# A transformer block in eight phases: the first stack copied head by head, and half of u for three token tiles ahead of the last AV

### Which function is being tuned?

```python
# x: (8, 1024, 256) f32; D = 256
x = x + 0.5 * ffn(layernorm(x))       # 16 heads of 16
x = x + attn(layernorm(x))            # 8 heads, no softmax: linear
x = x + 0.5 * ffn(layernorm(x))

def ffn(x):
    q, k, v = split16(x @ Wq), split16(x @ Wk), split16(x @ Wv)
    a = softmax(q @ k.T / sqrt(256))          # 1024 x 1024 for each head
    z = merge(a @ v)
    z = l2norm(l2norm(z @ Wo) @ Wff)
    return gelu(z, approximate=False)
```

### What does the change do?

The first stack alone is issued in another order. Head 0 is copied in two sides: eight half-size copies of side 0 as soon as the first two splits are there, and eight of side 1 after all four. Then SyncE issues head 1 and four terms of head 2, and GpSimd the last 12 copies (four of head 2, all of head 3), where it had 18. Each of the first four tiles waits for its own head. In the last phase a new step `u0` multiplies the first half of `o_T` for token tiles 0, 1 and 2 into their ring slots, placed between the AVs of the last two groups; `u` then adds only the second half there.

```diff
-    BY_POOL = 18
+    FIRST_BY_POOL = 2 * len(TERMS) + 4
...
         "TAIL": {
+            "u0": (4, 4.1, 4.2),
             "u": (7.9, 8.9, 14.5, 30.4, 31.7, 51.3, 53.3, 67.3),
...
+        begun = ("u0",) + step[1:]
+        if step[0] == "u" and part == 0 and begun in SLOT:
+            SLOT[step] = (SLOT[begun][0], None)
+            held[SLOT[begun][0]] = step
...
+        def wait_first(engine, c):
+            by_pool = min(len(TERMS), max(0, (c + 1) * len(TERMS) - FIRST_BY_POOL))
+            by_sp = 2 * len(TERMS) if c == 0 else len(TERMS) - by_pool
+            if by_sp:
+                engine.wait_ge(first_stacked[c], 16 * by_sp)
+            if by_pool:
+                engine.wait_ge(first_by_pool[c], 16 * by_pool)
...
+        def first_head_side(queue, side):
+            for t, term in enumerate(TERMS):
+                queue.dma_start(stack[0][FD * t:FD * (t + 1), side, 0, :],
+                                parts[0:FD, 3 * side + term[side], :]).then_inc(first_stacked[0], 16)
+
+        def first_stack(queue, first, last, done):
+            for c in range(1, HQ):
+                for t, (kp, qp) in enumerate(TERMS):
...
+                        queue.dma_start(stack[0][FD * t:FD * (t + 1), :, c, :],
+                                        parts[FD * 2 * c:FD * (2 * c + 1), kp:qp + 4:3 + qp - kp, :]
+                                        ).then_inc(done[c], 16)
...
+                    if (p, q) == (0, 0):
+                        for i in range(2):
+                            sp.wait_ge(*split_done(("qk", 0, i)))
+                        first_head_side(sp, 0)
                     wait_splits(sp, p, q // 2)
...
-                        stack_quarter(sp, 0, last=HQ * len(TERMS) - BY_POOL)
+                        first_head_side(sp, 1)
+                        first_stack(sp, 0, FIRST_BY_POOL, first_stacked)
...
-                    stack_quarter(nc.gpsimd, 0, first=HQ * len(TERMS) - BY_POOL, done=[stacked_by_pool])
+                    first_stack(nc.gpsimd, FIRST_BY_POOL, HQ * len(TERMS), first_by_pool)
...
-                    if i % QT == 0:
+                    if p == 0 and i < HQ:
+                        wait_first(pe, i)
+                    elif i % QT == 0:
                         pe.wait_ge(stacked[q % 2], stack_count(p, q))
-                    if (p, i) == (0, 0):
-                        pe.wait_ge(stacked_by_pool, 16 * BY_POOL)
...
+                elif kind == "u0":
+                    pe.wait_ge(*read_out("z", p, 0))
+                    for k in range(2):
+                        mm_cols(ps[:, k, 0:D], zT[:, 0, i * P:(i + 1) * P], wow[:, 0, k * D:(k + 1) * D],
+                                start=True, stop=False)
                 elif kind == "u":
...
-                    for h in range(HALVES):
+                    for h in range(1 if ("u0", p, i) in SLOT else 0, HALVES):
```

More of the change, by code:

```diff
@@ L145, in build_macaron @@
     SP_STEPS = ("load_xp", "load_xr", "stack1", "stack2", "stack3", "stack0", "store")
-    PSUM_STEPS = ("tile", "u", "gram", "xt2", "T", "VK", "G", "H", "y", "xt", "qk", "v", "weights")
+    PSUM_STEPS = ("tile", "u0", "u", "gram", "xt2", "T", "VK", "G", "H", "y", "xt", "qk", "v", "weights")
     PARTS = {"u": 2, "qk": 2, "v": 2, "y": 2, "gram": 4, "T": 3, "VK": 2, "G": 2, "H": 3}
@@ L218, in nth @@
         return RANK[engine][kind, p, i]
-    SLOT, held = {}, {}
+    SLOT, held, taken = {}, {}, 0
     for step, part in ORDER["pe"]:
-        if step[0] in PSUM_STEPS and part == 0:
-            n = len(SLOT) % SLOTS
+        begun = ("u0",) + step[1:]
+        if step[0] == "u" and part == 0 and begun in SLOT:
+            SLOT[step] = (SLOT[begun][0], None)
+            held[SLOT[begun][0]] = step
+        elif step[0] in PSUM_STEPS and part == 0:
+            n = taken % SLOTS
             SLOT[step] = (n, held.get(n))
             held[n] = step
+            taken += 1
     FIRST_SPLITS = [("qk", 0, 1), ("qk", 0, 2), ("qk", 0, 3)]
@@ L334, in build_macaron @@
         stacked = [sem(f"stacked{i}") for i in range(2)]
-        stacked_by_pool = sem("stacked_by_pool")
+        first_stacked = [sem(f"first_stacked{c}") for c in range(HQ - 1)]
+        first_by_pool = {c: sem(f"first_by_pool{c}") for c in (2, 3)}
         const_ready = sem("const_ready")
@@ L399, in stack_count @@
         def stack_count(p, quarter):
-            return ((QUARTERS * p + quarter) // 2 + 1) * STACK - (0 if quarter % 2 else 16 * BY_POOL)
+            return ((QUARTERS * p + quarter) // 2 + quarter % 2) * STACK
+        def wait_first(engine, c):
[5 more added lines that the diff above has]
+                engine.wait_ge(first_by_pool[c], 16 * by_pool)
         def norm_parts(p):
@@ L423, in split, with stack_quarter @@
             engine.wait_ge(done, at + 4)
-        def stack_quarter(queue, q, first=0, last=HQ * len(TERMS), done=stacked):
+        def stack_quarter(queue, q):
             for c in range(HQ):
                 for t, (kp, qp) in enumerate(TERMS):
+                    rows = FD * (2 * c + q % 2)
+                    queue.dma_start(stack[q % 2][FD * t:FD * (t + 1), :, c, :],
+                                    parts[rows:rows + FD, kp:qp + 4:3 + qp - kp, :]
+                                    ).then_inc(stacked[q % 2], 16)
+        def first_head_side(queue, side):
[5 more added lines that the diff above has]
+                for t, (kp, qp) in enumerate(TERMS):
                     if first <= c * len(TERMS) + t < last:
[L429 to L432, removed]
+                        queue.dma_start(stack[0][FD * t:FD * (t + 1), :, c, :],
+                                        parts[FD * 2 * c:FD * (2 * c + 1), kp:qp + 4:3 + qp - kp, :]
+                                        ).then_inc(done[c], 16)
         def wait_splits(engine, p, half):
@@ L526, in _ @@
                     if (p, i) == (0, 4):
-                        pool.wait_ge(stacked_by_pool, 16 * BY_POOL)
+                        for c in range(HQ):
+                            wait_first(pool, c)
                     pool.wait_ge(qk_act, staged((kind, p, i)))
@@ L530, in _ @@
                         q = (p, 0) if half else (p - 1, 2)
-                        for k in range(2):
+                        for k in range(1 if q == (0, 0) else 0, 2):
                             pool.wait_ge(stacked[k], stack_count(q[0], q[1] + k))
```

### What did one profiled run look like?

One profiled execution on the slowest core, in us unless ns is written; L12 is line 12 of the kernel. 1 busy time (PEld: TensorE's weight loads), 2 busy tenths in 40 slices (PEclk: granted clock), 3 DMA queues, 4 the chain that ended last, 5 costly groups with the idle time before them and its releaser, 6 DMA issues.

```text
span 2878.3 us, 87462 instructions
## 1 busy us (share of the span) xinstructions
PE 2668.9 (93%) x35680; PEld 1073.0 (37%) x35680; DVE 2668.2 (93%) x5390; ACT 2713.5 (94%) x5031; POOL 865.7 (30%) x1389
## 2 busy tenths in 40 slices
PE   5899999999999999999999999999989899998987
PEld 2233443434434344344443443333323333333422
DVE  4999898998989989899899999999999999999997
ACT  3999999999999999999999999999999999999997
POOL 2324204333143331432424313132331313233111
PEclk8999999999999999999999999999999999999999
DMA  5231242323422334123341243422324342232440
GB/s 125 51 81 29 52 104 50 72 44 60 105 38 53 75 60 102 31 53 84 60 96 32 52 92 60 93 59 56 81 44 101 60 98 54 56 80 45 86 89 16
DMA packets 151363, 192.90 MB, mean 67 GB/s; under 512 B 34001, under 2 KB 85713, under 8 KB 150962
## 3 DMA queue, kind: packets, MB, share of 16 engines
q1 hardware_dynamic: 150386, 186.13, 31.6%
q0 software_dynamic: 576, 1.18, 0.3%
HBM read 36.18 MB, written 16.78 MB: 18 GB/s over the span
## 4 chain that ended last, share of the span: by engine, by line
PE 35%; ACT 31%; DVE 26%; issue 6%; POOL 1%; SPq 1%; DMA 0%; DVEq 0%; ACTq 0%; POOLq 0%
ACT exp_ring L593 25%; DVE exp_ring L678 21%; PE ring L784 12%; PE ring L838 10%; PE o_acc L849 10%; PE ring L889 2%; ACT w_xn L604 2%; ACT xn_T L612 1%; DVE bn_stats L718 1%; ACT kq_stage L627 1%; DVE w_xn L695 1%; ACT ring L599 1%; DVE v_now L751 1%; ACT L604 1%; SPq L430 1%
## 5 line engine op out<-in xcount | busy, mean ns | idle before, releaser
L678 DVE TENSOR_SCALAR_CACHE_REDUCE exp_ring<-ring 128x1024 f32<-128x1024 f32 x2048 | 2410.0, 1214 | 117.9 <-PE ring L838 109.5
L593 ACT ACTIVATE exp_ring<-exp_ring,neg_max 128x1024 f32<-128x1024 f32 x2048 | 2333.0, 1143 | 89.8 <-DVE exp_ring L678 87.2
L838 PE MATMUL ring<-kq_stack 128*32 128x512 bf16 x16384 | 1175.2, 383 | 124.3 <-DVE exp_ring L678 81.7
L849 PE MATMUL o_acc<-exp_ring,v_scaled 128*32 128x512 f32 x8192 | 1080.1, 600 | 34.7 <-POOL v_scaled L546 25.1
L838 PEld LDWEIGHTS ring<-kq_stack 128*32 128x32 bf16 x16384 | 406.7, 96 | 1038.4 <-DVE exp_ring L678 417.9
L546 POOL TENSOR_TENSOR v_scaled<-v_now,exp_rsums 128x64 f32<-128x64 f32 x512 | 150.1, 293 | 1764.3 <-DVE exp_rsums L688 1746.5
L593 ACT ACTIVATION_READ_ACCUMULATOR exp_ring<-exp_ring,neg_max 128x1 f32 x2048 | 387.9, 189 | 0.0
L849 PEld LDWEIGHTS o_acc<-exp_ring,v_scaled 128*32 128x32 f32 x8192 | 252.7, 111 | 253.9 <-POOL v_scaled L546 43.8
L784 PE MATMUL ring<-ffn_wo_wowff,o_T 128*32 128x256 f32 x4096 | 244.1, 380 | 15.4 <-DVE o_T L685 14.1
L784 PE MATMUL ring<-xn_T,ffn_wqkv 128*32 128x512 f32 x2048 | 249.0, 607 | 8.0 <-DVE exp_ring L678 6.7
L784 PEld LDWEIGHTS ring<-ffn_wo_wowff,o_T 128*32 128x32 f32 x4096 | 133.1, 110 | 125.1 <-DVE exp_ring L678 26.1
(11 more groups left out here) (99 smaller groups left out, 1249.2 us busy)
## 6 DMA issues: line engine op xcount, KB each, us to landing
kq_stack<-kq_parts SPq DMA_DIRECT2D x2030, 64.0 KB, 2.4
x_post<-in_L_attn_x SPq DMA_DIRECT2D x8, 1024.0 KB, 8.6
x_slots<-x_post SPq DMA_DIRECT2D x8, 1024.0 KB, 5.4
x_prep<-x_slots SPq DMA_DIRECT2D x8, 1024.0 KB, 8.7
x_post<-x_slots SPq DMA_DIRECT2D x8, 1024.0 KB, 5.8
x_prep<-in_L_attn_x SPq DMA_DIRECT2D x7, 1024.0 KB, 9.1
out<-x_post SPq DMA_DIRECT2D x7, 1024.0 KB, 5.7
kq_stack<-kq_parts POOLq DMA_DIRECT2D x18, 64.0 KB, 4.6
```

What stands on the lines that cost most here:

```text
L593: nc.scalar.activation(e, e, ACT.Exp, bias=negmax[:, i % NM:i % NM + 1], scale=-1.0, accum_out=sums[:, g % EG, c:c + 1]).then_inc(exp_done, 1)
L678: nc.vector.tensor_scalar(E[:, (g % EG) * HQ + c, :].rearrange("p (b n) -> p b n", b=NB), ps, -1.0, None, ALU.mult, ALU.min, accum_out=neg ...
L838: last = mm(ps[k:k + COLS, n, :], kq[:, 0, c, j * P + k:j * P + k + COLS], kq[:, 1, c, n * BANK:(n + 1) * BANK], start=True, stop=True)
L849: last = mm(O[32 * c:32 * c + 32, n, :], vsc[a][:, g % EG, c, :], E[:, (g % EG) * HQ + c, n * BANK:(n + 1) * BANK], start=(a == 0 and j == ...
```

### How fast was the old version?

| | |
|---|---|
| median of 3 runs | 2878.8 us (2876.04 to 2882.07) |
| profiled execution | 2880.11 us, span 2878.3 us |
| busy PE / DVE / ACT / POOL | 2668.9 / 2668.2 / 2713.5 / 865.7 us |
| mean granted TensorE clock | 0.984 of full |
| score pass of VectorE, L678 | 2048 of 1214 ns |
| exponential of ScalarE, L593 | 2048 of 1143 ns |
| the kernel's first score matmul | 49.31 us |
| its first score pass on VectorE | 50.40 us, after 18.74 us idle |

### Faster or slower?

Run time stayed within half a per cent, down by 0.18%.

| | before | after |
|---|---|---|
| median of 15 runs | 2879.5 us (2875.59 to 2882.24) | 2874.73 us (2871.01 to 2875.78) |
| span of the profiled execution | 2878.3 us | 2872.9 us |
| busy PE / DVE / ACT | 2668.9 / 2668.2 / 2713.5 us | 2670.2 / 2667.4 / 2713.4 us |

The time fell by 4.8 us; the ratio is 0.9982, with a 95% interval of 0.9975 to 0.9989. The busy time of the engines is the same within 2 us, so it was idle time at the two ends that went.

What follows compares the result with a forecast made beforehand. The first stack alone holds the start; then VectorE and ScalarE limit, and TensorE paces u up to the last norm. Start 3.1 plus end 1.8 makes 4.9 us: 2878.8 - 4.9 = 2873.9 us, range 2870.5 to 2877.5.

Steps and rivals of the forecast that it cites:

- The step that was mis-sized: At the start, head 2's copies land at 48.4 us, where the last copy landed at 49.2 us before.
- tiles 0 and 1 being out of tile 2's way: At the start, tile 2 no longer stands behind two tiles of 1.15 us, 2.3 us in all.
- The end of GpSimd's traffic: In the first stack, GpSimd's 12 copies instead of 18 should be gone by about 39.7 us.
- only two full copies until then: SyncE issues about two full copies until GpSimd's traffic ends, then ten at 0.63 us, done at 46.0 us.
- The term that was left out: After the start, VectorE and ScalarE are the limit, so the first tiles' gain, 3.1 us, should reach the end whole.
- The end was right in mechanism: In the tail, halves of three u tiles take 2.6 us off, some 0.8 us delays the last AV: 1.8 us net.
- The feared other side: Issue slow per copy, not per byte: SyncE done at 51 us, u's halves give nothing, 2880.6 us; no separate chance given.

### Why was the prediction right, and where it was not?

The prediction was 2873.9 us; 2874.73 us was measured, 4.8 us faster than before against 4.9 us forecast. Start and end both gain, as forecast, and by sizes near the forecast ones. That the sum came out to 0.1 us is luck: at the start one term was far too small and a loss behind it was left out, the end was 0.4 us better than forecast, and 1 us of what the profiles show was not timed.

- **The main cause at the start.** The first stack, the copies of q and k that the first score tiles need, is filled from two queues that collide: while GpSimd's copies are under way, issuing one copy takes SyncE up to 2.7 us instead of 0.6 us. The change ends this stretch at 39.5 us instead of 44.3 us. Counted from GpSimd's first copy, the stack is whole after 16.56 us instead of 18.70 us, and the fifth score pass of VectorE starts 3.65 us sooner. With all four heads waited for at once, 2.65 us of that stayed (that kernel was 3.9 us faster than before); the wait by heads is worth the other 1.0 us, or up to 1.9 us if the short product for v in that profile was chance.
- **Which piece does it.** With the kernel before and only GpSimd's share cut from 18 copies to 12, the fifth pass was already 3.0 us sooner (timed: 2.4 us faster, ratio 0.9992, 0.9983 to 1.0002). With the change but 18 copies by GpSimd, it was 3.95 us sooner and the time 6.4 us shorter than before, ratio 0.9980 (0.9970 to 0.9989), which overlaps the change's own interval. With the share cut and the early half-size copies issued only after all four splits, nothing was left (0.2 us later than before). The eight early half-size copies thus pay for cutting head 0 into sixteen; beside a share of 12 they add nothing to when the stack is whole (16.3 to 16.6 us after GpSimd's first copy in three profiles with them, 16.34 us without). So the smaller share of GpSimd alone ends the copies as soon as the whole change does.
- **The step that was mis-sized: when the stack is whole.** The prediction gave the start 3.1 us: 0.8 us for the stack being whole sooner (48.4 instead of 49.2 us) and 2.3 us for tiles 0 and 1 being out of tile 2's way. The second came out: the third pass was 2.35 us later when all four heads were waited for at once. But the stack was whole 2.1 us sooner, at 47.2 us. Two errors lie behind the 0.8 us. The end of GpSimd's traffic was right (39.7 us forecast, slow issues until 39.5 us), but the prediction let SyncE issue only two full copies until then, in 4.5 us, about the 2.3 us each of the kernel before; in fact three took 1.34, 1.01 and 0.88 us, and the last issue ended at 45.4 and not at 46.0 us. And it added the 2.4 us of landing to the end of the last issue, where the trace counts it from the issue's start, 0.6 us too much.
- **The term that was left out: v.** The prediction let all that the first tiles gain reach the end, as VectorE and ScalarE are the limit from there on. The third pass was 4.40 us sooner, but the fifth only 3.62 us. Between them VectorE waits for TensorE's product for v, which stands behind tile 3: 0.56 us before, 1.35 us after, as v started 0.43 us later after the third pass and took 0.36 us longer. So 3.6 us were left where 3.1 had been forecast.
- **The end was right in mechanism and a little small in size.** The first halves of u for three token tiles are multiplied ahead of the last AV (the product of exponentials and v). Forecast: 2.6 us of TensorE work off the path, less 0.8 us by which that AV is delayed, 1.8 us. Measured: what follows the AV of u fell from 14.02 to 11.43 us, the AV was delayed by 0.59 us, and 2.2 us were gained from the last reciprocal of the exponential sums to the end. The same 2.2 us appear in the kernel before with this part alone (25.86 us instead of 28.06 us), and vanish when the change is made without it (28.11 us). In the time that part alone gave 1.6 us, ratio 0.9994 (0.9985 to 1.0003), which can't be told from nothing.
- **What the medians don't keep.** Added up, the 3.6 us at the fifth pass and the 2.2 us at the end make 5.8 us in the profiles, and 4.8 us was timed. At the last reciprocal, counted from GpSimd's first copy, the profile shows 3.2 us of the start's 3.65. In the other kernels' single profiles the stretch between the fifth pass and that reciprocal moved from 0.3 us gained to 2.5 us given back (that with GpSimd's share alone cut). A single profile is a weak witness here: of that kernel's ten executions the five with a mean granted TensorE clock of 0.985 or 0.986 took 2875.0 to 2877.3 us, the five with 0.983 or 0.984 2879.0 to 2880.2 us, and the profiled one is of the latter. Which stretch gives or takes was not isolated, so this loss stays open.
- **The feared other side did not come.** That four of the half-size copies take 2.7 us each too would have given 2880.6 us; the sixteen took 10.57 us, 0.66 us each. Its mechanism is not refuted, though: with the early ones issued late, half-size copies in the slow stretch took up to 1.42 us, as full-size ones do beside 12 copies by GpSimd (up to 1.45 us). In the change fourteen of the sixteen go out before the slow stretch begins at 34.5 us.

The page "DMA: Bandwidth & Descriptors" of the Trainium skill, section "Issuing engines are not separate DMA queues", says that DMAs of all issuing engines run on the same 16 DMA engines and interleave. The trace agrees: between 36 and 42 us of the kernel before both queues move data, GpSimd's with 92% of the engines' time and SyncE's with 7%, and SyncE's issue goes from 0.59 us to 2.66 us. The section also says that issuing from several engines only saves the sequencer's time, which is usually small beside the transfer; for these 64 KB copies it isn't small, since SyncE alone issues one each 0.63 us with the DMA engines 58% busy (45.0 to 49.3 us of the kernel before).

### What carries over to other kernels?

When two queues share a batch of small copies, don't infer the split from which of them ends last: here SyncE's ended last already, and it ended 2.6 us sooner with six copies more, as GpSimd had six fewer. Look at the issue times of one queue while the other's transfers run, and measure a few splits. A wait by pieces helps only as far as the work behind the pieces can move up too; here the product for v, ordered after the fourth tile, took back 0.8 of 4.4 us. When the last operation of a phase leaves TensorE idle ahead of it, half of the next product fits there if its first operand is ready, and it gains what it takes off the tail less what it delays.

### What did the runs show of the hardware that was not expected?

How much a collision of queues costs is not set by its length alone. SyncE's issues beside GpSimd's went 0.6, 1.7, 1.8, 2.7, 2.7, 2.7 us with 18 copies by GpSimd, and up to 3.4 us in the kernel before with the early halves of u; with 12 none was over 1.5 us, in any of five kernels. But with 18 and head 0's first side ahead of them none was over 1.75 us. What sets the length was not isolated. Six copies fewer by GpSimd and six more by SyncE brought SyncE's last issue 2.6 us forward (17.5 us for 14 copies, 15.2 us for 20, and 0.2 us of earlier start).

The TensorE clock stood at half when the first tiles ran, in every kernel. These are stretches of the kernel before and of the changed one (window; busy us and instructions of PE, PEld, DVE, ACT, POOL; granted clock; DMA share; GB/s).

```profile
45.00:49.30 4.30, 0.00 (x0) 0.02 (x1) 0.00 (x0) 0.00 (x0) 0.00 (x0) 0.50 0.58 97
49.30:52.80 3.50, 3.49 (x32) 1.15 (x32) 2.40 (x5) 1.13 (x2) 0.00 (x0) 0.50 0.96 323
```

```profile
45.00:49.00 4.00, 2.58 (x28) 0.87 (x24) 1.95 (x3) 1.24 (x2) 0.00 (x0) 0.50 0.70 162
49.00:52.00 3.00, 3.00 (x44) 1.47 (x40) 1.66 (x4) 2.39 (x4) 0.00 (x0) 0.63 1.06 311
```

TensorE had been idle since 34.4 us before, and ran only 8 matmuls at 39.5 us and 8 at 44.7 us after; neither brought the clock to full. The same 32 matmuls for v took 2.72 us before, 3.08 us after, and 2.16 and 2.00 us in the two kernels whose four tiles ran in one piece at 45.4 and 46.7 us. The mean granted clock over v was 0.70, 0.62, 0.88 and 0.94. It is tempting to put this down to the tiles that trickle in by heads, but the kernel before runs its four tiles in one piece too, and so does the one before with the early halves of u added:

```profile
47.00 3.60 PE L844 MATMUL ring<-kq_stack 128*32 128x512 bf16 x32 [14.47 <-DMA kq_stack<-kq_parts]
...
50.52 3.09 PE L790 MATMUL ring<-ffn_wqkv,xn_T 128*32 128x256 f32 x32
```

Its v took as long as the changed kernel's. So the moment at which the clock rose from 1.2 to 2.4 GHz was worth up to 1.1 us at the start (3.09 against 2.00 us), and no run here shows that the order of the copies set it. The page "TensorE: Matmul & The Clock Gate" of the Trainium skill, section "What's actually happening", has the half clock as the default that activity releases. These rows agree: 0.50 after the idle time and over the first tiles, then a rise during v.
